# A graph network kernel: the attention stage without engine loops, and the last stage with features on partitions

**Trace summary.** How to read it: one execution, slowest core, us unless ns; L and a number is a source line. 1 busy time by engine, 2 the same in 40 slices (tenths; PEclk the granted TensorE clock), 3 DMA queues, 4 the chain that set the end, 5 groups by cost and what they waited for, 6 DMA issues and landing times. The chain is left out here.

```text
span 6221.6 us, 105124 instructions
## 1 busy us (share of the span) xinstructions
PE 5219.9 (84%) x23584; PEld 3327.1 (53%) x23585; DVE 4174.4 (67%) x9276; ACT 1938.0 (31%) x6955; POOL 2759.2 (44%) x2845
## 2 busy tenths in 40 slices
PE   7999996999999778889885888887878788878892
PEld 3444443555555355566563666666656666666440
DVE  3776775444444354444445988898989988889558
ACT  6211110000000033333332544444444444445211
POOL 0000007777777500000003777777777777777004
PEclk9999998999999989999997988889899989889996
DMA  3222226777777811111112555455555555557105
GB/s 118 87 87 81 90 80 205 210 210 210 210 210 210 172 48 47 48 48 43 46 44 64 137 136 136 128 134 132 133 134 135 136 135 133 131 130 133 31 0 158
DMA packets 316188, 740.08 MB, mean 119 GB/s; under 512 B 64236, under 2 KB 137964, under 8 KB 309548
## 3 DMA queue, kind: packets, MB, share of 16 engines
q0 software_dynamic: 163168, 497.60, 30.2%
q1 hardware_dynamic: 110444, 136.75, 8.8%
q10 hardware_dynamic: 42336, 103.38, 4.3%
HBM read 631.49 MB, written 105.98 MB: 119 GB/s over the span
## 5 line engine op out<-in xcount | busy, mean ns | idle before, releaser
L1110 POOL DMA_INDIRECT rowsE<-gat_rows,stageE x1856 | 1774.5, 956 | 646.9 <-issue 475.8
L649 POOL DMA_INDIRECT rowsB<-rel_rows,stageB x926 | 904.2, 977 | 1247.3 <-ACT stageB L636 947.2
L728 PE MATMUL p_sumB<-rowsB,hotB 128*128 128x512 f32 x1852 | 1015.8, 637 | 169.8 <-DMA rowsB<-rel_rows,stageB 131.0
L1297 PE MATMUL p_sE<-rowsE,hotE 128*128 128x260 f32 x3712 | 1056.1, 447 | 0.0
L1169 ACT ACTIVATE rowsE<-rowsE,weightE 128x65 f32<-128x65 f32 x3712 | 915.1, 335 | 5.2 <-issue 0.3
L1297 PEld LDWEIGHTS p_sE<-rowsE,hotE 128*128 128x128 f32 x3712 | 802.2, 224 | 164.7 <-issue 12.1
L551 PE MATMUL p_oA<-acc,hTA 128*128 128x512 f32 x1960 | 854.7, 593 | 0.0
L713 DVE TENSOR_TENSOR acc<-acc,p_sumB 128x513 f32 x463 | 319.6, 690 | 668.5 <-PE p_sumB L729 667.5
L551 PEld LDWEIGHTS p_oA<-acc,hTA 128*128 128x128 f32 x1960 | 367.9, 191 | 435.5 <-issue 435.5
L729 PEld LDWEIGHTS p_sumB<-ones,hotB 128*128 128x128 f32 x1852 | 353.9, 191 | 445.9 <-issue 445.9
L1023 POOL MEMSET parts<- 128x2352 bf16 x1 | 2.1, 2057 | 1186.8 <-POOLq L743 1186.8
(11 more groups left out here) (202 smaller groups left out, 6696.9 us busy)
## 6 DMA issues: line engine op xcount, KB each, us to landing
placeE<-local_rows SPq DMA_DIRECT2D x464, 128.0 KB
rel_rows<-acc ACTq DMA_DIRECT2D x49, 1024.0 KB, 3.9
rowsE<-gat_rows,stageE POOLq DMA_INDIRECT x1856
rowsB<-rel_rows,stageB POOLq DMA_INDIRECT x926, 3.7
gat_rows<-tableC ACTq DMA_DIRECT2D x98, 134.0 KB, 2.0
xinA<-in_x SPq DMA_DIRECT2D x49, 256.0 KB, 2.6
base_rows<-acc ACTq DMA_DIRECT2D x49, 256.0 KB, 4.2
xinC<-in_x SPq DMA_DIRECT2D x49, 256.0 KB, 3.5
```

The costliest lines, as they stand in the source:

```text
L649: nc.gpsimd.indirect_dma_start(out=rows[u][j][:], out_offset=None, in_=g["rel_rows"], in_offset=bass.IndirectOffsetOnAxis(ap=stage[:, u, j ...
L728: T.matmul(p_sum[:, v, 0:D], hot[:, v, j], rows[u][j][:], start=(j == 0), stop=(j == SG - 1))
L1110: nc.gpsimd.indirect_dma_start(out=rows[u5][:, t], out_offset=None, in_=g["gat_rows"], in_offset=bass.IndirectOffsetOnAxis(ap=stage[:, u5, ...
L1297: m = T.matmul(p_s[:, i, 0:TW], hot[:, v, i * SG + j], rows[w][:, i * SG + j, 0:TW], start=(j == 0), stop=(j == SG - 1))
```

**Old kernel.**

| what | us |
|---|---|
| median of 3 runs | 6227.65 (6216.39 to 6243.91) |
| profiled execution | 6223.36 |
| its span | 6221.6 |
| attention edges, first `changeE` to last | 3384.7 to 5786.8 |
| last stage, first `invF` (after 11.1 us of waiting for `biasF`) | 5810.3 |
| last stage, sums with `ones` | 5824.5 to 6048 |
| last stage, GpSimd's first `yF` (after the second pass) | 6106.2 |

**Task.**

```python
def gat_conv(x, src, dst, W, att_src, att_dst, bias):
    h = jnp.einsum('nd,dhc->nhc', x, W)
    a_s = jnp.sum(h * att_src, axis=-1)
    a_d = jnp.sum(h * att_dst, axis=-1)
    e = jax.nn.leaky_relu(a_s[src] + a_d[dst], NEG_SLOPE)
    m = jax.ops.segment_max(e, dst, num_segments=N)
    ex = jnp.exp(e - m[dst])
    denom = jax.ops.segment_sum(ex, dst, num_segments=N)
    alpha = ex / (denom[dst] + 1e-16)
    out = jax.ops.segment_sum(alpha[:, :, None] * h[src], dst, num_segments=N)
    return out.reshape(N, HEADS * C_HEAD) + bias
fwd = gat_conv(x, src, dst, W_f, att_src_f, att_dst_f, bias_f)
bwd = gat_conv(x, dst, src, W_b, att_src_b, att_dst_b, bias_b)
fused = jnp.concatenate([fwd, bwd], axis=1) @ W_fuse + b_fuse
mean = jnp.mean(fused, axis=0)
var = jnp.mean(jnp.square(fused - mean), axis=0)
normed = (fused - mean) * jax.lax.rsqrt(var + BN_EPS) * bn_gamma + bn_beta
return jax.nn.relu(normed)
```

**Patch.** In `gat_edges` all five engines' loops become steps written out, with constant addresses and constants to wait on (the block numbers are still loaded into registers). The stage's buffers are freed before `fuse`. `fuse` goes by groups of 4 blocks (13 groups, the last of one block): TensorE transposes the combined rows, the weights are now the stationary operand, and the fused features land on the partitions; ScalarE adds the biases as it copies; VectorE takes the statistics with `bn_stats`; scale and shift are one value per partition, so ScalarE does scale, shift and relu in one operation, TensorE transposes back, and VectorE adds the residual, which the sync engine loads in groups into five buffers; stores go by group too. GpSimd has no work in it. Lines taken out are in the listing above; of them only some are shown here.

```diff
+def all_steps(total, unroll, lag, step):
+    for k in range(total + lag):
+        step(k, k % unroll, k // unroll)
...
-            gat_edges(nc, a, dict(locals()))
+            with ExitStack() as attention:
+                local = sb(attention, "local", [P, 2, NTILE_UP])
+                parts = sb(attention, "parts", [P, 2, NB, PARTS, 2 * H], BF16)
+                first = sb(attention, "first", [2 * H, NBATCH])
+                gat_scores(nc, a, dict(locals()))
+                gat_edges(nc, a, dict(locals()))
             fuse(nc, a, dict(locals()))
...
-            run_steps(pool, NBATCH, UNROLL, 0, step)
+            all_steps(NBATCH, UNROLL, 0, step)
...
-            run_steps(dve, NBATCH, UNROLL, 3, step)
+            all_steps(NBATCH, UNROLL, 3, step)
...
 def fuse(nc, a, g):
...
+    acc, ident, eps_col = g["acc"], g["ident"], g["eps_col"]
     sb, ps, sems = g["sb"], g["ps"], g["sems"]
     HC = H * C
...
+    GB = 4
+    GN = GB * P
+    NFULL = (NB + GB - 1) // GB
+    RING = 5
     sides = acc[:, 0:2 * NB * TW].rearrange("p (d w) -> p d w", d=2)
+    heads = acc[:, 0:2 * NB * TW].rearrange("p (d j c) -> p d j c", d=2, c=HW)
+    groups = [range(i * GB, min((i + 1) * GB, NB)) for i in range(NFULL)]
     with ExitStack() as ctx:
         wf = sb(ctx, "wfF", [P, KD, D])
...
+        vec = sb(ctx, "vecF", [4 * KD, P])
+        cols = sb(ctx, "colsF", [P, 4, KD])
+        inv = sb(ctx, "invF", [P, 2, NB * H])
+        comb = sb(ctx, "combF", [P, 2 * GB, D])
+        combT = sb(ctx, "combTF", [P, 2, KD, GN])
+        stats = sb(ctx, "statsF", [P, KD, NFULL, 6])
+        mv = sb(ctx, "mvF", [P, KD, 2])
+        scale = sb(ctx, "scaleF", [P, KD])
+        shift = sb(ctx, "shiftF", [P, KD])
+        mid = sb(ctx, "midF", [P, RING, GB, D])
+        p_t = ps(ctx, "p_tF", [P, KD, 512])
+        p_f = ps(ctx, "p_fF", [P, KD, 512])
+        (s_vec, s_w, s_vecT, s_cols, s_inv, s_comb, s_t, s_combT, s_f, s_fused, s_stats, s_mv, s_sd,
+         s_chain, s_scale, s_shift, s_z, s_zT, s_y) = sems(
+            ctx, "f_vec f_w f_vecT f_cols f_inv f_comb f_t f_combT f_f f_fused f_stats f_mv f_sd "
+                 "f_chain f_scale f_shift f_z f_zT f_y")
         s_mid = sems(ctx, " ".join(f"f_mid{i}" for i in range(RING)))
         s_out = sems(ctx, " ".join(f"f_out{i}" for i in range(RING)))
         block = ctx.enter_context(nc.Block())
...
+        def fused(i, f):
+            n = len(groups[i]) * P
+            at = i * GB * TW + (f % 2) * n
+            return sides[:, f // 2, at:at + n]
+        def group_rows(ap, i):
+            return ap[groups[i][0] * P:(groups[i][-1] + 1) * P].rearrange("(j p) f -> p j f", p=P)
         @block.sync
         def _(sp):
+            def rows_of(name):
+                return a["L1_gnn_" + name].rearrange("(c p) -> c p", p=P)
+            for d, t in enumerate("fb"):
+                sp.dma_start(vec[2 * d:2 * d + 2], rows_of("bias_" + t)).then_inc(s_vec, 16)
+            for i, name in enumerate(("b_fuse", "bn_gamma", "bn_beta")):
+                sp.dma_start(vec[KD * (i + 1):KD * (i + 2)], rows_of(name)).then_inc(s_vec, 16)
             sp.dma_start(wf[:], a["L1_gnn_W_fuse"].rearrange("(k p) f -> p k f", p=P)).then_inc(s_w, 16)
...
+            for i in range(NFULL):
+                if i >= RING:
+                    sp.wait_ge(s_out[i % RING], i // RING * 16)
+                sp.dma_start(mid[:, i % RING, 0:len(groups[i])], group_rows(g["mid_rows"], i)).then_inc(s_mid[i % RING], 16)
         @block.vector
         def _(dve):
...
                 ins.then_inc(s_chain, 1)
                 dve.wait_ge(s_chain, chain[0])
...
+            for lo, hi in ((0, GB * H), (GB * H, NB * H)):
+                link(V.tensor_scalar(inv[:, :, lo:hi], heads[:, :, lo:hi, C], 1e-16, None, ALU.add))
+                link(V.reciprocal(inv[:, :, lo:hi], inv[:, :, lo:hi]))
+            for i in range(-1, NFULL + 1):
+                if i + 1 < NFULL:
+                    if i >= 1:
+                        dve.wait_ge(s_t, KD * i)
+                    for k in groups[i + 1]:
+                        V.tensor_tensor(comb[:, k % (2 * GB)].rearrange("p (d h c) -> p d h c", d=2, h=H),
+                                        heads[:, :, k * H:(k + 1) * H, 0:C],
+                                        inv[:, :, k * H:(k + 1) * H].unsqueeze(3).broadcast_to([P, 2, H, C]), ALU.mult).then_inc(s_comb, 1)
+                if i >= 1:
+                    real = min(len(groups[i - 1]) * P, N - groups[i - 1][0] * P)
+                    for f in range(KD):
+                        dve.wait_ge(s_fused, KD * (i - 1) + f + 1)
+                        V.bn_stats(stats[:, f, i - 1], fused(i - 1, f)[:, 0:real]).then_inc(s_stats, 1)
+            dve.wait_ge(s_stats, KD * NFULL)
+            for f in range(KD):
+                V.bn_aggr(mv[:, f], stats[:, f].rearrange("p i s -> p (i s)")).then_inc(s_mv, 1)
             dve.wait_ge(s_sd, 1)
             link(V.reciprocal(scale[:], scale[:]))
...
+            V.tensor_tensor(scale[:], scale[:], cols[:, 2], ALU.mult).then_inc(s_scale, 1)
+            dve.wait_ge(s_scale, 1)
+            link(V.tensor_tensor(shift[:], mv[:, :, 0], scale[:], ALU.mult))
+            V.tensor_tensor(shift[:], cols[:, 3], shift[:], ALU.subtract).then_inc(s_shift, 1)
+            for k in range(NB):
+                dve.wait_ge(s_zT, k + 1)
+                i, j = k // GB, k % GB
+                if j == 0:
+                    dve.wait_ge(s_mid[i % RING], i // RING * 16 + 16)
+                V.tensor_tensor(mid[:, i % RING, j], p_t[:, k % KD], mid[:, i % RING, j], ALU.add).then_inc(s_y, 1)
         @block.scalar
         def _(act):
             S = nc.scalar
...
+            act.wait_ge(s_vecT, 1)
+            S.copy(cols[:].rearrange("p i c -> p (i c)"), p_f[:, 0, 0:4 * KD]).then_inc(s_cols, 1)
+            act.wait_ge(s_cols, 1)
+            for i in range(NFULL + 1):
+                if i < NFULL:
+                    n = len(groups[i]) * P
+                    for c in range(KD):
+                        act.wait_ge(s_t, KD * i + c + 1)
+                        if i >= 2:
+                            act.wait_ge(s_f, KD * (i - 1))
+                        S.activation(combT[:, i % 2, c, 0:n], p_t[:, c, 0:n], ACT.Identity, bias=cols[:, 0, c:c + 1]).then_inc(s_combT, 1)
+                if i >= 1:
+                    n = len(groups[i - 1]) * P
+                    for f in range(KD):
+                        act.wait_ge(s_f, KD * (i - 1) + f + 1)
+                        S.activation(fused(i - 1, f), p_f[:, f, 0:n], ACT.Identity, bias=cols[:, 1, f:f + 1]).then_inc(s_fused, 1)
+            act.wait_ge(s_mv, KD)
+            S.activation(scale[:], mv[:, :, 1], ACT.Sqrt, bias=eps_col[:]).then_inc(s_sd, 1)
+            act.wait_ge(s_shift, 1)
+            def store(i):
+                act.wait_ge(s_y, groups[i][-1] + 1)
+                act.dma_start(group_rows(a["out"], i), mid[:, i % RING, 0:len(groups[i])]).then_inc(s_out[i % RING], 16)
+            for i in range(NFULL):
+                if i >= 3:
+                    store(i - 3)
+                for f in range(KD):
+                    S.activation(fused(i, f), fused(i, f), ACT.Relu, scale=scale[:, f:f + 1], bias=shift[:, f:f + 1]).then_inc(s_z, 1)
+            for i in range(NFULL - 3, NFULL):
+                store(i)
             for u in range(RING):
...
+                act.wait_ge(s_out[u], 16 * len(range(u, NFULL, RING)))
         @block.tensor
         def _(pe):
             T = nc.tensor
...
+            pe.wait_ge(s_vec, 16 * 5)
+            T.transpose(p_f[:, 0, 0:4 * KD], vec[:], ident[0:4 * KD, 0:4 * KD]).then_inc(s_vecT, 1)
+            for i in range(NFULL + 1):
+                if i < NFULL:
                     for c in range(KD):
...
+                        if i >= 1:
+                            pe.wait_ge(s_combT, KD * (i - 1) + c + 1)
+                        for j, k in enumerate(groups[i]):
+                            if c == 0:
+                                pe.wait_ge(s_comb, k + 1)
+                            t = T.transpose(p_t[:, c, j * P:(j + 1) * P], comb[:, k % (2 * GB), c * P:(c + 1) * P], ident[:])
+                        t.then_inc(s_t, 1)
+                if i == 0:
+                    pe.wait_ge(s_w, 16)
+                    pe.wait_ge(s_cols, 1)
+                if i >= 1:
+                    q, n = i - 1, len(groups[i - 1]) * P
+                    pe.wait_ge(s_combT, KD * (q + 1))
+                    for f in range(KD):
+                        if q >= 1:
+                            pe.wait_ge(s_fused, KD * (q - 1) + f + 1)
+                        for c in range(KD):
+                            m = T.matmul(p_f[:, f, 0:n], wf[:, c, f * P:(f + 1) * P], combT[:, q % 2, c, 0:n], start=(c == 0), stop=(c == KD - 1))
+                        m.then_inc(s_f, 1)
+            for k in range(NB):
+                i = k // GB
+                pe.wait_ge(s_z, KD * (i + 1))
```

(74 more changed lines are left out.)

**Forecast.** GpSimd's gathers and a nearly full VectorE were taken to bound the attention stage, TensorE and then transfers the last stage: 6228 - 85 (attention) - 125 (last stage) = 6018, said as 6020 us, range 5960 to 6085.

**Outcome.** New time over old: 0.9649, so faster.

The changed kernel takes 6012.59 us (median of 4 runs, 6008.35 to 6017.2) against 6232.77 us of the kernel before (4 runs): ratio 0.9649, 95% interval 0.9625 to 0.9673. The profiled executions have spans of 6015.5 and 6221.6 us, 206.1 us apart.

What follows compares the result with a forecast made beforehand.

Steps and rivals of the forecast that it cites:

- The turns of VectorE's loop: Attention stage: VectorE's stops of 3.7 to 3.9 us, once in ten batches, vanish with the loops; 80 us at most.
- the turns of other engines: Attention stage: stalls that other engines' loop turns pass on may add some gain beyond VectorE's 80 us; no size given.
- The floor of the gathers: Attention stage: GpSimd's gathers and gaps need at least 9.6 us a batch; 9.98 expected from 10.36, saving 85 us.
- The first pass of the last stage: Last stage, TensorE full: nine passes of 0.43 us a block in place of eleven, 190 us instead of 232.
- The pass of differences and squares: Last stage, up to 6106 us: 58 us shrink to a few small operations, about 5 us; gain 53 us.
- The earlier start of the stage: Last stage: its start no longer waits for the broadcast rows, about 5 us gained.
- The last pass: End of last stage: VectorE's work falls to 34 us, transfers remain, 101 or 84 us; taken as 90 instead of 115.
- The way to the other side: Attention stage: fetching written-out code stalls every batch 1 us, costing 232 us, kernel 6250 us; chance of slower 0.03.

**Why the prediction was right, and where its terms were off.**

The main cause of the measured gain of 220 us is the last stage. The new last stage alone, with the attention stage in its loops, gives 151 us (ratio 0.9755). The other part is VectorE's loop in the attention stage: that one written out alone gives 56 us (ratio 0.9907). Both were measured against executions of the kernel before with a median of 6223.16 us, 10 us less than the 6232.77 of the main comparison; together they make 207 us, and 6223.16 - 6012.59 is 211. The predicted total, 6020 us, was met by 6012.59, and that it was met so closely is luck: two errors of opposite sign cancel, 85 us forecast and 52 measured in the attention stage, 125 forecast and 157 measured in the last stage.

**The turns of VectorE's loop.** The forecast said that VectorE's stops at the turns of its loop, once in ten batches, go away, at most 21 x 3.8 = 80 us, and that this is where the stage gains. The place is right: with only VectorE's loop written out the stage took 2343 us, with all five 2350, before 2402. The size was read from two of the longest: there are 20 stops of 2.6 to 3.9 us, 66 us together. GpSimd lost 66 us in gaps longer than its usual 0.3 us, 50 of them right behind a stop; the other 16 stand elsewhere, and no run parts the stops from the 37 us of short waits before `factorE` that went with the same loop. The extra that the forecast thought the turns of other engines might add was not seen. The Trainium skill (Runtime: NRT & Kernel Launch, Instruction fetch mechanics) says that a taken branch to code outside the fetched window makes the engine wait for a transfer; the 2.6 to 3.9 us before the first operation of VectorE's loop body fit that, but no run here looked at fetching itself.

**The floor of the gathers.** The forecast put what GpSimd's gathers need at no less than 9.6 us a batch, by taking GpSimd's 138.6 us of waits on TensorE (in 2000 us) as free time, and expected 9.98 us a batch after the change. This term was mis-sized, and it is why the stage gained 52 and not 85 us. Of those 138.6 us, 269 gaps x 0.30 us = 81 us are the gap that stands before every gather; only some 58 us in 2000 were real. Eight gathers of 0.967 + 0.305 us are 10.18 us, and the batch now takes 2349.7 / 231 = 10.17 us. An estimate from the gathers of the kernel before with the same gap, 8 x (0.956 + 0.305) = 10.09 us a batch, would have allowed a gain of 71 us at most (2402.1 - 231 x 10.09); that the gathers are a little longer after the change took another 20 us of it. It is shown from both sides: with one gather of eight left out the batch fell to 9.37 us and VectorE was 98% busy; with half the bytes in each gather the stage stayed at 2347.8 us (6010.92 us in all).

**The first pass of the last stage.** The forecast had TensorE go over a block nine times in place of eleven, because the sums by a product with ones are gone: forecast 42 us, measured 39. The block went from 4.73 to 3.87 us as forecast.

**The pass of differences and squares.** Forecast was a gain of 53 us from its shrinking to a few small operations, measured 51: 58.2 us became 6.9 us (2.8 us up to ScalarE's first scaling), since mean and variance now come out of statistics that VectorE takes under TensorE's first pass. The earlier start of the stage, which no longer waits for broadcast rows, gave 10.5 us in place of 5.

**The last pass.** Forecast 90 us in place of 115, measured 59.1 (63.2 from ScalarE's first scaling). This term was mis-sized: the forecast took the old pass's rate, 202 GB/s, as near to what the DMA engines can do and scaled it by a fifth. That rate was VectorE's own pace. Its operation of 0.69 us took 1.63 us beside GpSimd; with GpSimd's multiplication moved to VectorE in the old kernel the pass fell, in the one trace of it, from 115.4 to 104.2 us although VectorE had half as many operations again, and the same transfers moved 237 GB/s. With one addition a block and no work on GpSimd the transfers pace the pass, at 403 to 412 GB/s for most of it: 20.5 MB in 59 us, 347 GB/s on the average. Transfers of 256 KB in place of 1024 KB left it at 58.2 us. The Trainium skill (SBUF — State Buffer, Who interferes with whom) says that a VectorE instruction with two inputs in SBUF contends with a GpSimd instruction that reads SBUF and one waits until the other is done; the trace of the kernel before agrees: the operation that clips and adds, issued while GpSimd's was running, took 1.63 us (0.69 alone), while the other operation of the block, which began in the gap between two of GpSimd's, kept its 0.68 and GpSimd's took 1.65 us (1.27 for its first, which had VectorE idle beside it).

**The way to the other side.** The forecast's strongest reason for a slower kernel was that code written out for all engines has to be fetched and stalls every batch by 1 us. It didn't: over 2000 us of the attention stage no gap of GpSimd was over 0.3 us, and the batch took 10.17 us.

**What to carry to other kernels.**

Before an engine's waits are called slack, see how many gaps of the same length they consist of. Here a constant gap of 0.30 us stood before each gather, whatever the profile put it down to, and GpSimd with only such gaps was full at a busy share of 75% (1774 of 2350 us). A transfer rate seen in a pass that an engine paces is no limit of the DMA engines: here it rose from 214 to 347 GB/s when the engine's work was cut. And look which engine's loop reaches the one that sets the pace: of five loops written out here, one gave all of the gain.

**What was not expected of the hardware.**

- The DMA engines held 403 to 412 GB/s of loads and stores together for nearly all of 39 us, with packets of 2 KB and transfers of 1024 KB; with transfers of 256 KB it was 391 to 408 GB/s.
- An indirect gather of 128 rows takes GpSimd 0.94 to 0.95 us in most cases with 0.30 us before it, whether a row has 268 or 134 numbers.
- The gathers of the kernel after are slightly slower on average than before (967 against 956 ns), with single ones of 1.17 to 1.33 us among those of 0.95. What lengthens these is open.
